# Expert rows of layer 1: spread over seven pairs and added, already weighted, in DRAM

## The edit

Experts now have steps in pairs 1 to 7, 66 places of 107 tiles, up to step 10 of pair 7. A token's 64 gate weights are kept behind its 256 numbers in the gathered row (320 numbers), so VectorE copies an expert's own weight from there and scales the rows by it as it evicts them. GpSimd then adds the rows by an indirect DMA with an addition into `y_sum` in DRAM, which is set to zero in pair 0; the addition of an expert waits for that of the one before, and is issued one step with an expert later than the rows are ready. After the last expert `y_sum` is loaded (1 MB), and VectorE adds it once to `acc`. The gathers and adds of pairs 6 and 7 and the slot weights of pair 1 fall away, the buffer of evicted rows has four places in place of two, and GpSimd takes the norm's power at step 2 of a pair in place of step 7, ahead of the weight splits. All pairs but the first now use one score bank. Empty places in an expert's list point to spare rows behind the tokens.

```diff
+FIRST_EXPERT_PAIR, LAST_EXPERT_TILE = 1, 12
+WX = D + E0
 def expert_steps():
-    places = [(p, s) for p in range(FIRST_EXPERT_PAIR, FIRST_COMBINE_PAIR) for s in range(2 * TT)
-              if s not in ((0, 3) if p == FIRST_COMBINE_PAIR - 1 else (0, 3, 6))]
-    assert len(places) == E0 + 2
+    tiles = [(p, s) for p in range(FIRST_EXPERT_PAIR, NP) for s in range(2 * TT)]
+    tiles = tiles[1:len(tiles) - 2 * TT + LAST_EXPERT_TILE]
+    n = E0 + 2
+    places = [tiles[i * len(tiles) // n] for i in range(n)]
     return {place: i for i, place in enumerate(places)}
...
-        self.experts = FIRST_EXPERT_PAIR <= off < FIRST_COMBINE_PAIR
-        self.combine = off >= FIRST_COMBINE_PAIR
+        self.experts = off >= FIRST_EXPERT_PAIR
...
-        y_sb = sb0("y_sb", 2, 2, D)
+        y_sb = sb0("y_sb", RING, 2, D)
...
# SyncE
-                        sp.wait_ge(s_ye, e + 2)
-                        rows = y_rows[e * CAP:(e + 1) * CAP, :]
-                        sp.dma_start(rows.rearrange("(h p) d -> p h d", h=2), y_sb[0:HC, e % 2, :, :]).then_inc(s_yst[e % 2], 16)
...
+            sp.wait_ge(s_ys, 1 + E0)
+            for i in range(RING):
+                sp.wait_ge(s_yst[i], 32 * (E0 // RING))
+            sp.dma_start(moe, y_sum[0:T, :].rearrange("(c p) d -> p c d", p=P)).then_inc(s_moe, 16)
# GpSimd
             def gather_tokens(n):
                 if n >= RING:
                     pool.wait_ge(s_T, n - RING + 1)
+                    pool.wait_ge(s_keep, n - RING + 1)
...
-            def gather_results(t, k):
...
+            def add_results(n):
+                pool.wait_ge(s_ye, n + 2)
+                if n:
+                    pool.wait_ge(s_yst[(n - 1) % RING], 32 * ((n - 1) // RING + 1))
+                for h in range(2):
+                    g.indirect_dma_start(y_sum, bass.IndirectOffsetOnAxis(ap=idx[0:HC, 2 * n + h:2 * n + h + 1], axis=0),
+                                         y_sb[0:HC, n % RING, h, :], None, compute_op=ALU.add).then_inc(s_yst[n % RING], 16)
...
                 for s in range(2 * TT):
                     i = pair.step(s)
-                    if i is not None and i + RING - 1 < E0:
-                        gather_tokens(i + RING - 1)
+                    if s == 2:
+                        power(pair)
                     if s == 3:
                         split_lo(wvg_sb, wvg_hi, wvg_lo, pair.at(2, 2))
                     if s == 5 and not pair.last:
                         split_lo(wqks_sb, wqks_hi, wqks_lo, pair.at(2, 3))
-                    if s == TT - 1:
-                        power(pair)
+                    if i is not None and i + RING - 1 < E0:
+                        gather_tokens(i + RING - 1)
+                    if i is not None and i >= 3:
+                        add_results(i - 3)
+                if pair.last:
+                    add_results(E0 - 1)
                 scale_wo(pair)
# VectorE
+            def keep_weights(n):
+                dve.wait_ge(s_T, n + 1)
+                V.tensor_copy(slot_w[0:HC, n % 4, :].unsqueeze(2), xg[0:HC, n % RING, :, D + n:D + n + 1]).then_inc(s_keep, 1)
             def expert_y(n):
                 dve.wait_ge(s_ys, n + 2)
-                dve.wait_ge(s_yst[n % 2], (n // 2 + 1) * 16)
-                V.tensor_copy(y_sb[0:HC, n % 2, :, :], YB[0:HC, :].rearrange("p (h d) -> p h d", h=2)).then_inc(s_ye, 1)
+                if n >= RING:
+                    dve.wait_ge(s_yst[n % RING], n // RING * 32)
+                dve.wait_ge(s_keep, n + 1)
+                for h in range(2):
+                    last = V.tensor_scalar(y_sb[0:HC, n % RING, h, :], YB[0:HC, h * D:(h + 1) * D],
+                                           slot_w[0:HC, n % 4, h:h + 1], 0.5, ALU.mult, ALU.mult)
+                last.then_inc(s_ye, 1)
...
                 if pair.last:
                     root_mean_square(pair, 1)
+                    dve.wait_ge(s_moe, 16)
+                    dve.wait_ge(s_gD, pair.taken(pair.use("wo", 3))[1])
+                    link(V.tensor_tensor(acc[:], acc[:], moe, ALU.add))
                     normalise(pair, 1)
```

More of the change, by code:

```diff
@@ L27 @@
 EP = E0 + 4
-FIRST_EXPERT_PAIR, FIRST_COMBINE_PAIR = 1, 6
+FIRST_EXPERT_PAIR, LAST_EXPERT_TILE = 1, 12
+WX = D + E0
 def expert_steps():
-    places = [(p, s) for p in range(FIRST_EXPERT_PAIR, FIRST_COMBINE_PAIR) for s in range(2 * TT)
-              if s not in ((0, 3) if p == FIRST_COMBINE_PAIR - 1 else (0, 3, 6))]
-    assert len(places) == E0 + 2
+    tiles = [(p, s) for p in range(FIRST_EXPERT_PAIR, NP) for s in range(2 * TT)]
+    tiles = tiles[1:len(tiles) - 2 * TT + LAST_EXPERT_TILE]
+    n = E0 + 2
+    places = [tiles[i * len(tiles) // n] for i in range(n)]
     return {place: i for i, place in enumerate(places)}
@@ L120, in build @@
 def build(nc, x, wqks, wvg, wo, gnw, gate0, w0, wqkv, wsw, gate1, w1, out):
-    xn_rows = nc.dram_tensor("xn_rows", (T, D), F32, kind="Internal").ap()
-    y_rows = nc.dram_tensor("y_rows", (JUNK + 1, D), F32, kind="Internal").ap()
+    xn_rows = nc.dram_tensor("xn_rows", (T + CAP, WX), F32, kind="Internal").ap()
+    y_sum = nc.dram_tensor("y_sum", (T + CAP, D), F32, kind="Internal").ap()
     xn_rows1 = nc.dram_tensor("xn_rows1", (T, D), F32, kind="Internal").ap()
@@ L184, in build @@
         fits = sb0("fits", TT, E0)
-        row_i = sb0("row_i", TT, 8, dt=I32)
+        token_m = sb0("token_m", TT)
         over_p = sb0("over_p", 1)
@@ L209, in build @@
         sc16 = sb0("sc16", 16)
-        room = sb0("room", RING * (WROW + 2 * D))
+        room = sb0("room", RING * (WROW + 2 * WX))
+        slot_w = sb0("slot_w", 4, 2)
         wex = room[:, 0:RING * WROW].rearrange("p (r n) -> p r n", r=RING)
-        xg_room = room[:, RING * WROW:RING * (WROW + 2 * D)]
+        xg_room = room[:, RING * WROW:RING * (WROW + 2 * WX)]
         xg = xg_room.rearrange("p (r h d) -> p r h d", r=RING, h=2)
         xgT = sb0("xgT", 2, KD, CAP)
-        yg = room[:, 0:2 * TOP0 * D].rearrange("p (a b d) -> p a b d", a=2, b=TOP0)
+        moe = room[:, 0:TT * D].rearrange("p (c d) -> p c d", c=TT)
         eT = sb0("eT", T)
@@ L232, in build @@
         oT = sb0("oT", 2, T)
-        y_sb = sb0("y_sb", 2, 2, D)
+        y_sb = sb0("y_sb", RING, 2, D)
         sil_s = sb0("sil_s", 2, CAP)
         hT_s = sb0("hT_s", 2, CAP)
+        empty, spare = (sil_s[:, i, 0:P] for i in range(2))
         ranks = [buf[:, 0:12 * E0].rearrange("p (c e) -> p c e", e=E0) for buf in
@@ L282, in build @@
             s_gfull s_gD s_gA s_e s_eb s_rT s_sc s_mask s_out s_okD s_oA s_st s_stc s_sub s_pv s_th s_ms s_pw s_on
-            s_att s_chosen s_rank s_slot s_xnd s_zero s_rowhot s_colhot s_list0 s_colid s_idx s_flag s_flagi
-            s_T s_Te s_gus s_sl s_hs s_ys s_ye s_cadd s_w8
+            s_att s_chosen s_rank s_slot s_xnd s_zero s_rowhot s_colhot s_list0 s_colid s_idx s_flag s_flagi s_prob s_probd s_keep s_moe
+            s_T s_Te s_gus s_sl s_hs s_ys s_ye s_w8
             s_qkv s_qkve s_qms s_qpw s_thw s_wvv s_t3 s_t3e s_rqk s_done s_gates s_tick s_wh s_wl s_xh s_xl
@@ L290, in build @@
          s_ms, s_pw, s_on, s_att, s_chosen, s_rank, s_slot, s_xnd, s_zero, s_rowhot, s_colhot, s_list0, s_colid, s_idx,
-         s_flag, s_flagi, s_T, s_Te, s_gus, s_sl, s_hs, s_ys, s_ye, s_cadd, s_w8,
+         s_flag, s_flagi, s_prob, s_probd, s_keep, s_moe, s_T, s_Te, s_gus, s_sl, s_hs, s_ys, s_ye, s_w8,
          s_qkv, s_qkve, s_qms, s_qpw, s_thw, s_wvv, s_t3, s_t3e, s_rqk, s_done, s_gates, s_tick, s_wh, s_wl, s_xh, s_xl,
@@ L296, in build @@
         s_xg = [sem(f"s_xg{i}") for i in range(RING)]
-        s_yst = [sem(f"s_yst{i}") for i in range(2)]
-        s_yg = [sem(f"s_yg{i}") for i in range(4)]
+        s_yst = [sem(f"s_yst{i}") for i in range(RING)]
         s_bx = [sem(f"s_bx{i}") for i in range(RX)]
@@ L324, in _ @@
             sp.dma_start(gate1_sb[:], gate1).then_inc(s_gate[1], 16)
-            sp.wait_ge(s_c, 5)
-            sp.dma_start(y_rows[JUNK:JUNK + 1, :], pbd[0:1, 0, :, :].rearrange("p a b -> p (a b)")).then_inc(s_zero, 16)
             sp.wait_ge(s_xn, TT)
-            sp.dma_start(xn_rows.rearrange("(c p) d -> p c d", p=P), xn[:]).then_inc(s_xnd, 16)
+            sp.dma_start(xn_rows[0:T, 0:D].rearrange("(c p) d -> p c d", p=P), xn[:]).then_inc(s_xnd, 16)
             for e in range(RING):
@@ L350, in body @@
                     i = pair.step(s)
-                    if i is not None and i >= 2:
+                    if i is not None and 2 <= i < E0 + 2 - RING:
                         e = i - 2
-                        sp.wait_ge(s_ye, e + 2)
-                        rows = y_rows[e * CAP:(e + 1) * CAP, :]
-                        sp.dma_start(rows.rearrange("(h p) d -> p h d", h=2), y_sb[0:HC, e % 2, :, :]).then_inc(s_yst[e % 2], 16)
[L356 to L360, removed]
+                        sp.wait_ge(s_ys, e + 2)
+                        sp.wait_ge(s_we[e % RING], experts_loaded(e))
```

(85 more changed lines are left out.)

## What the kernel has to compute

```python
logits = jnp.einsum('th,eh->te', x, gate_w)
probs = jax.nn.softmax(logits, axis=-1)
topk_w, topk_idx = jax.lax.top_k(probs, TOP_K)                     # 8 of 64
combine = (jax.nn.one_hot(topk_idx, NUM_EXPERTS) * topk_w[..., None]).sum(axis=1)
def step(acc, inp):
    w13_e, w2_e, c = inp
    g = x @ w13_e[:INTER].T
    u = x @ w13_e[INTER:].T
    o = (jax.nn.silu(g) * u) @ w2_e.T
    return (acc + c[:, None] * o, None)
...
x = x + _L0_attn_ref(xn, ...) + _L0_ffn_ref(xn, L0_ffn_gate_w, L0_ffn_w13, L0_ffn_w2)
```

## The kernel as it stood

| what | before |
|---|---|
| time, median of 3 runs | 1110.58 us (1108.67 to 1114.84) |
| the profiled execution: its time, its span | 1105.66 us, 1103.9 us |
| busy: TensorE, VectorE, ScalarE, GpSimd | 87%, 63%, 35%, 37% of the span |
| chain that ended last, by engine | TensorE 68%, VectorE 18%, issue 5%, ScalarE 4%, DMA 2%, GpSimd 2% |
| eviction of an expert's rows (VectorE, L1440) | 64 of 687 ns |
| gathers of tokens (GpSimd, L485), of results (L492) | 128 of 938 ns, 64 of 1015 ns |
| from issue to landing, median: gather of tokens, of results, store of an expert's rows, load of x (1 MB) | 3.1, 2.7, 2.2, 5.8 us |

### Its profile

One profiled execution on the slowest core, in us unless ns is written; L12 is line 12 of the kernel. 1 busy time (PEld: TensorE's weight loads), 2 busy tenths in 40 slices (PEclk: granted clock), 3 DMA queues, 4 the chain that ended last, 5 costly groups with the idle time before them and its releaser, 6 DMA issues.

```text
span 1103.9 us, 16510 instructions
## 1 busy us (share of the span) xinstructions
PE 955.6 (87%) x5540; PEld 818.4 (74%) x5540; DVE 693.6 (63%) x1413; ACT 390.4 (35%) x1135; POOL 413.9 (37%) x387
## 2 busy tenths in 40 slices
PE   3878798999899999989998997787659689999997
PEld 3656686888798788968887875565448578887786
DVE  5778666545554554466455566666466867655687
ACT  2334421443243234324432431330325545553221
POOL 3100540343145024404531075375120576662770
PEclk9988988999999899999999998998868689999999
DMA  5000130562165036405531332122056146685441
GB/s 194 34 1 11 40 90 1 147 185 84 33 185 174 26 92 187 137 1 161 181 103 33 101 116 70 45 71 74 0 211 262 52 144 181 183 150 120 141 141 39
DMA packets 63333, 115.91 MB, mean 105 GB/s; under 512 B 9489, under 2 KB 36242, under 8 KB 63250
## 3 DMA queue, kind: packets, MB, share of 16 engines
q1 hardware_dynamic: 47890, 77.06, 21.4%
q0 software_dynamic: 15360, 37.77, 13.5%
HBM read 88.57 MB, written 26.22 MB: 104 GB/s over the span
## 4 chain that ended last, share of the span: by engine, by line
PE 68%; DVE 18%; issue 5%; ACT 4%; DMA 2%; POOL 2%; DVEq 0%; POOLq 0%; ACTq 0%
PE bank L620 13%; PE bank L674 8%; PE bank L707 6%; PE bank L682 5%; PE bank L1013 5%; PE bank L730 4%; PE bank L870 3%; PE bank L1026 3%; PE bank L772 2%; PE bank L845 2%; PE bank L696 2%; DVE pbd L1549 2%; PE bank L775 2%; PE bank L848 2%; PE bank L851 2%
## 5 line engine op out<-in xcount | busy, mean ns | idle before, releaser
L485 POOL DMA_INDIRECT room<-xn_rows,idx x128 | 120.0, 938 | 352.1 <-PE bank L664 296.8
L568 POOL DMA_INDIRECT xn<-xn_rows,row_of x80 | 86.2, 1078 | 42.8 <-PE bank L1003 28.6
L674 PE MATMUL bank<-xgT,room 128*128 128x192 f32 x512 | 97.2, 335 | 0.0
L674 PEld LDWEIGHTS bank<-xgT,room 128*128 128x128 f32 x512 | 90.0, 196 | 5.1
L1484 DVE TENSOR_TENSOR masked<-bank,causal 128x256 f32<-128x256 f32 x128 | 53.5, 420 | 60.4 <-PE bank L730 60.0
L492 POOL DMA_INDIRECT room<-y_rows,row_i x64 | 64.9, 1015 | 35.6 <-issue 20.8
L1162 ACT ACTIVATE th<-bank 128x512 f32<-128x512 f32 x32 | 19.1, 598 | 156.3 <-PE bank L620 156.3
L1013 PE MATMUL bank<-wres,room 128*128 x320 | 67.7, 335 | 5.6 <-ACT room L1260 5.6
L1440 DVE COPY y_sb<-bank 96x512 f32<-96x512 f32 x64 | 43.9, 687 | 41.0 <-PE bank L682 41.0
L682 PE MATMUL bank<-room,hT_s 128*96 128x256 f32 x256 | 67.2, 386 | 0.3 <-DVE hT_s L1435 0.3
L845 PE MATMUL bank<-v_sb,masked 128*128 128x128 f32 x256 | 50.9, 286 | 19.1 <-DVE masked L1484 13.6
(11 more groups left out here) (297 smaller groups left out, 2549.5 us busy)
## 6 DMA issues: line engine op xcount, KB each, us to landing
room<-in_w SPq DMA_DIRECT2D x64, 384.0 KB, 3.8
y_rows<-y_sb SPq DMA_DIRECT2D x64, 192.0 KB, 2.2
wres<-in_w SPq DMA_DIRECT2D x4, 2560.0 KB, 19.6
y_rows<-room SPq DMA_DIRECT2D x80, 128.0 KB, 2.7
wvg_sb<-in_wvg SPq DMA_DIRECT2D x8, 512.0 KB, 5.9
wqks_sb<-in_wqks SPq DMA_DIRECT2D x8, 384.0 KB, 5.7
wst<-in_wsw SPq DMA_DIRECT2D x8, 384.0 KB, 3.2
xn_rows<-xn SPq DMA_DIRECT2D x2, 1024.0 KB, 11.6
```

Of the source, the lines that this page charges most:

```text
L485: g.indirect_dma_start(xg[0:HC, n % RING, h, :], None, xn_rows, bass.IndirectOffsetOnAxis(ap=idx[0:HC, 2 * n + h:2 * n + h + 1], axis=0)). ...
L568: g.indirect_dma_start(bx[:, n % RX, :], None, xn_rows1, bass.IndirectOffsetOnAxis(ap=row_of[:, n:n + 1], axis=0)).then_inc(s_bx[n % RX], 16)
L674: last = mm(GU[:, gu * CAP:(gu + 1) * CAP], wex[:, n % RING, w:w + P], xgT[:, n % 2, k, :], start=k == 0, stop=k == KD - 1)
```

## Expected

The prediction took TensorE to set the pace in the five expert pairs. About 36 us, plus 2 or 3 for slot weights, would go; net 38 - 8 - 8 - 4 = 18 us, giving 1092 us, 1068 to 1114 in 8 cases of 10.

## On the chip

Run time went down by 2.7%.

The changed kernel takes 1080.34 us (median, 1079.01 to 1083.50), the kernel before beside it 1109.62 (1107.56 to 1114.84): the ratio is 0.9733, 95% interval 0.9692 to 0.9775. The profiled executions differ by 24.2 us in span. These lines of the page of after answer to the table of before and to the earlier trace rows; in part 5 the columns are busy us and mean ns, then the idle time ahead and what ended it.

A forecast was written before the change was run, and what follows sets the result against it.

The forecast's parts named there:

- The combine of pairs 6 and 7: Pairs 6 and 7, 157.8 us together: gathers, 64 adds and waiting masks were forecast to cost some 31 us, all removable.
- The step that failed: Empty pairs' pricing: an empty step costs 1.55 us and an expert about 2.5, so an empty pair takes about 68.
- The last pair: Pair 7, which projects no next pair: forecast at perhaps 10 us less than an empty pair's 68.
- Five more us: Pair 5, at 108.1 us: about 5 us for the stores before the first gather, counted as removable.
- The slot weights of pair 1: Pair 1: dropping the slot weights was forecast to save 2 or 3 us more.
- The experts cost the same wherever they stand: All pairs: moving experts to other steps or pairs was forecast not to change their cost.
- Longer evictions: VectorE's eviction of 687 ns: about 0.25 us more for each expert, 16 in all, half of it on the path.
- The end: After the last expert: two additions in DRAM and a 1 MB load, about 19 us, of which 8 are exposed.
- Late weight splits: GpSimd, issuing four indirect transfers for an expert, 5 us against a pitch of about 5.5: 4 us allowed.
- The strongest way to be slower: Additions in DRAM taking 8 us or more to land: over 10 us for an expert, kernel near 1130 us.

## Looking back

### Why the prediction was right, and where its terms were off

The forecast was 1092 us (1068 to 1114), faster by 18; the kernel takes 1080.34 in place of 1109.62, faster by 29 in the medians and 24.2 in the spans of the traces. The main cause is the one forecast: the combine of layer 1's expert rows stood on the path and has left it. The old kernel with only the gathers and adds of pairs 6 and 7 left out took 1085.11 us beside 1105.16, 20.0 less (those two pairs: 160.7 to 141.9 us, of which 11.6 were TensorE's waits for VectorE behind the adds and 5.7 a lower granted clock); with only the slot weights of pair 1 left out (the VectorE operations that pick each token's 8 weights) 1097.63, 7.5 less (pair 1: 110.7 to 97.1). That is 27.5 us by the medians and 32.4 by the traces, of which about 11 came back. That the total came out close is partly luck: the combine was put too high, the slot weights too low, and of the 20 us that were to come back 16 were expected of the evictions and the end, where only 2 are seen.

Term by term:

- **The combine of pairs 6 and 7 was put at 31 us: it was 19.** The step that failed is the one that priced a step without an expert at 1.55 us and an expert at 2.5. Both were read in the first scan of a pair with experts and used for all 16 steps of an empty one. With the combine left out such a step took 1.80 us in the first scan of pair 6 and 2.47 in the second, 0.48 of it a wait of TensorE for the mask. An empty pair takes 74.4 us, not 68, and an expert costs 1.9, not 2.5. The last pair, put at 10 us less than an empty one, was only 6.9 less (67.5).
- **Five more us were seen in pair 5, ahead of the first gather: they were not there.** They were read from the distance of two copies on GpSimd, the later of which waited for a store, off the path. At ScalarE, which follows TensorE, pair 5 takes 100.8 us before, and 101.9 with the combine left out.
- **The slot weights of pair 1 were put at 2 or 3 us: 7.5 by the medians, 13.6 between two traces.** This is the term with the largest error the other way. The 24 operations and a copy keep VectorE busy for about 18 us, all of it in one scan, between masks that TensorE waits for; the mean granted clock was 0.83 there, and 1.00 without them. In another trace that has the slot weights (the combine left out) pair 1 took 105.5 us, so some 5 of the 13.6 vary between executions.
- **"The experts cost the same wherever they stand" was right for TensorE:** 1.87 us spread, 1.89 dense. It was silent on GpSimd. With the additions in DRAM but the experts back in five pairs, the kernel took 1138.07 us: about 6.0 us of issue on GpSimd for an expert (the forecast had 5), against a step of 4.07 to 4.28 us, leave gathers behind, and TensorE waits for them. So spreading brings nothing by itself, and the rest does not pay without it.
- **Longer evictions were put at 8 us on the path: none can be seen.** The scaled halves keep VectorE busy for 55.8 us in place of 43.9, and the 64 small copies add 25.8 (median 0.16, but some far longer, see below), so 37.7 us in all and not 16. Yet the price of an expert on TensorE's path did not rise by more than it can be read to, about 0.1 us (6 over all 64).
- **The end was put at 8 us exposed: it was 2.** The load of 1 MB was issued at 760.19 us and took 5.4, and VectorE was ready for it at 766.5. What is exposed is the norm's power, 4.92 us in place of 2.93 (below).
- **Late weight splits were put at 4 us: about 10 in the traces, 6.5 by the medians.** GpSimd splits the next pair's weights into a high and a low part. With the split of `wqks` one step earlier and all additions in place, the kernel took 1073.81 us; with no additions at all 1073.96. In the changed kernel TensorE waited 2.14 us for that split in pair 2 and 2.37 in pair 4, and the granted clock then fell to 0.51 and 0.57 in stretches of 3 to 4 us.
- **The strongest way to be slower, an addition that takes 8 us to land, did not come:** the median was 3.4 us, the longest 7.5. The danger was the order on GpSimd. With the norm's power back at step 7, behind the transfers of the scan, VectorE waited 28.3 us for it in seven pairs, and the kernel took 1106.93 us beside 1107.28 of the kernel before: the gain was gone (in the traces 18.2 of the 25.6 us in the seven pairs).

The sum of the traces: 32.4 off, 11.0 back for the additions, 25.6 seen in the seven pairs. Some 4 us are not placed, or 9 with the lower value of the slot weights. Pairs 2 to 4 of the old code differ by as much between two traces that execute the same steps there: 301.2 us at a mean granted clock of 0.97 to 0.98, and 297.0 at 1.00. So the rest is of the size by which the clock alone moves a trace, and no other cause is claimed.

### What to carry to other kernels

Price a step in each stage that has it, not in one: here an empty step was read as 1.55 us between steps with an expert, and took 1.80 in one scan and 2.47 in the other of an empty pair. Cut stages at an engine that follows the bottleneck. Small operations on an engine that others wait for reach the path even where that engine is far from full: 18 us of slot weights cost 7.5 to 13.6, with VectorE busy for 63% of the span. When work moves to an idle engine with one stream in order, what matters is what stands behind it there: the power and the weight split, 3.4 and 2.3 us each, decided over about 27 and 7 us of the kernel's time by the medians, 18 and 10 in the traces.

### What the runs showed of the hardware

An indirect DMA with an addition into DRAM keeps GpSimd for 1.46 us (median), where a gather of as many rows took 0.95 to 1.0 in the same stretch, and lands 3.4 us after issue (3.2 to 7.5), the gather 3.0. Over the kernel GpSimd spent 191.5 us on issuing additions and waited 29.0 us for earlier ones to land.

The norm's power on GpSimd, 128x16, took 2.93 us in the kernel before, and 4.92 at the end of the changed one, where VectorE adds two buffers of 128x2048 at the same time (start us, us, engine; of after, VectorE's and GpSimd's timeline):

```profile
766.54 2.29 DVE L1571 TENSOR_TENSOR acc<-acc,room 128x2048 f32<-128x2048 f32 x1
771.73 0.18 DVE L1471 TENSOR_TENSOR sc<-pw,rs 128x16 f32<-128x16 f32 x1 [2.91 <-POOL pw L545]
```

```profile
766.71 4.92 POOL L545 TENSOR_TENSOR pw<-ss,neg_half 128x16 f32<-128x16 f32 x1 [7.47 <-DVE ss L1467]
```

VectorE began 0.17 us earlier and ended at 768.83, and 2.80 us later the power was done: about as if it had begun only then. The Trainium skill, "SBUF — State Buffer", section "SBUF: two separate sides", says that a VectorE operation with two inputs in SBUF and a GpSimd operation that reads SBUF share a pair of ports, that the first to start holds it for the whole instruction, and that the other waits. The trace agrees: 4.92 - 2.93 = 2.0 us longer, beside an overlap of 2.1.

The other way round, VectorE's small copies of an expert's weights (96x2, median 0.16 us) were at times far longer. Ten of the 64 took 0.8 to 2.9 us, and each of these ended 0.02 to 0.04 us after a copy or a weight split of GpSimd that ran beside it. The longest, from VectorE's and then GpSimd's timeline of after, ended at 240.26 and the split at 240.23:

```profile
237.38 2.88 DVE L1436 COPY slot_w<-room 96x2 f32<-96x2 f32 x1
```

```profile
237.40 2.83 POOL L471 TENSOR_TENSOR wvg_lo<-wvg_sb,wvg_hi 128x1024 fp32r<-128x1024 f32 x1
```

A wait of 2.14 us on TensorE in pair 2 was followed, from 249.8 to 253.2 us, by a granted clock of 0.51, about the lower level (1.2 GHz), although TensorE worked without a gap there; with the wait gone the clock stayed at 1.00. The wait cost about twice its length: pair 2 is 4.2 us shorter without it, and pair 4, with a wait of 2.37, 4.1.
